# The D·u term of a state-space layer: from a VectorE instruction to an accumulating DMA

**Profile.** How to read it: one execution, slowest core, us unless ns; L and a number is a source line. 1 busy time by engine, 2 the same in 40 slices (tenths; PEclk the granted TensorE clock), 3 DMA queues, 4 the chain that set the end, 5 groups by cost and what they waited for, 6 DMA issues and landing times.

```text
span 1574.1 us, 17157 instructions
## 1 busy us (share of the span) xinstructions
PE 1273.4 (81%) x4966; PEld 922.0 (59%) x4966; DVE 1301.1 (83%) x1571; ACT 886.1 (56%) x1948; POOL 1197.2 (76%) x626
## 2 busy tenths in 40 slices
PE   3874563988979988988878997999978898889977
PEld 2641121765667747766756766775766576646546
DVE  6699875698879987999988986998889897977834
ACT  4642352584757656575757665775747374545532
POOL 0544888786898869887997779887988789896840
PEclk8586886899999979999989998999999998979989
DMA  4774443775496728685676748784868559455640
GB/s 165 263 268 146 161 147 106 267 256 175 144 317 208 244 89 268 232 259 164 201 250 231 221 145 274 227 246 148 256 224 251 181 172 302 140 191 188 211 152 27
DMA packets 129790, 319.50 MB, mean 203 GB/s; under 512 B 14984, under 2 KB 29712, under 8 KB 119200
## 3 DMA queue, kind: packets, MB, share of 16 engines
q1 hardware_dynamic: 112224, 272.91, 50.8%
q0 software_dynamic: 11328, 35.66, 9.5%
q10 hardware_dynamic: 6144, 9.83, 1.8%
HBM read 259.75 MB, written 39.71 MB: 190 GB/s over the span
## 4 chain that ended last, share of the span: by engine, by line
PE 28%; issue 22%; POOL 21%; DVE 11%; DMA 5%; ACT 4%; SPq 1%; DVEq 0%; ACTq 0%; POOLq 0%
PE prod L997 23%; POOL hxc L737 8%; DVE state L1382 7%; POOL dbu L726 7%; DMA xs<-slot_x 4%; POOL slot_x L713 3%; PE prod L1049 1%; PE prod L1184 1%; PE prod L1002 1%; PE prod L1185 1%; DVE hxc L1350 1%; ACT state L804 1%; POOL hxc L743 1%; DVE prod L1426 1%; DVE late L1452 1%
## 5 line engine op out<-in xcount | busy, mean ns | idle before, releaser
L1382 DVE TENSOR_TENSOR_SCAN state<-state,carry,dbu 128x512 f32<-128x512 f32 x512 | 657.1, 1283 | 117.3 <-ACT state L804 79.0
L726 POOL TENSOR_TENSOR dbu<-dtu,bb 128x1024 f32<-128x1024 f32 x256 | 624.9, 2444 | 52.8 <-DVE state L1382 45.9
L737 POOL TENSOR_TENSOR hxc<-hxc 128x1024 f32<-128x1024 f32 x155 | 370.2, 2388 | 176.1 <-DVE hxc L1350 176.1
L804 ACT ACTIVATE state<-dt,par 128x512 f32<-128x512 f32 x512 | 352.7, 692 | 73.9 <-DVE hxc L1350 58.8
L1350 DVE TENSOR_TENSOR hxc<-state,cb 128x512 f32<-128x512 f32 x512 | 353.4, 690 | 36.2 <-DVE state L1382 0.5
L997 PE MATMUL prod<-late 128*128 128x256 f32 x1136 | 276.0, 401 | 21.6 <-issue 20.9
L997 PE MATMUL prod<-xsT,late 128*128 128x256 f32 (+1 forms) x1280 | 269.7, 365 | 20.7 <-issue 8.8
L997 PEld LDWEIGHTS prod<-late 128*128 128x128 f32 x1136 | 233.3, 208 | 59.7 <-issue 32.0
L997 PEld LDWEIGHTS prod<-xsT,late 128*128 128x128 f32 x1280 | 225.5, 195 | 69.7 <-issue 32.3
L1049 PE MATMUL prod<-hxc,ident 128*128 128x512 f32 x212 | 123.4, 715 | 69.1 <-DVE hxc L1350 57.8
L802 ACT COPY carry<-state 128x1 f32<-128x1 f32 x384 | 61.0, 159 | 200.1 <-DVE hxc L1350 192.0
(11 more groups left out here) (166 smaller groups left out, 1318.4 us busy)
## 6 DMA issues: line engine op xcount, KB each, us to landing
bb<-bc_rows SPq DMA_DIRECT2D x256, 256.0 KB, 5.8
cb<-bc_rows SPq DMA_DIRECT2D x256, 256.0 KB, 4.8
late<-moe SPq DMA_DIRECT2D x40, 1028.0 KB, 5.1
late<-moe SPq DMA_DIRECT2D x40, 1024.0 KB, 6.3
hxc<-hxc POOLq DMA_DIRECT2D x36, 512.0 KB, 7.9
slot_x<-xc SPq DMA_DIRECT2D x18, 512.0 KB, 6.0
xs<-slot_x SPq DMA_DIRECT2D x31, 256.0 KB, 6.5
slot_y<-ys ACTq DMA_DIRECT2D x31, 256.0 KB, 5.2
```

The costliest lines, as they stand in the source:

```text
L726: nc.gpsimd.tensor_tensor(dbu[:, v % 3, :, :], dtu[:, n % 2, 2 * h:2 * h + 2, :], b, ALU.mult).then_inc(dbu_ready, 1)
L737: nc.gpsimd.tensor_tensor(hxc[:, to, :, :], hxc[:, to, :, :], hxc[:, piece, :, :], ALU.add).then_inc(summed, 1)
L804: nc.scalar.activation(state[:, k % STATES, :], dt[:, (2 * n + h) % 3, k % 2, :], ACT.Exp, scale=par[:, P_ALOG + col(k):P_ALOG + col(k) + ...
L1382: nc.vector.tensor_tensor_scan(state[:, k % STATES, :], state[:, k % STATES, :], dbu[:, v % 3, c, :], carry[:, n % 2, col(k):col(k) + 1], ...
```

**Old kernel.**

| what | value |
|---|---|
| time, median of 3 runs | 1577.09 us (1577.0 to 1577.52) |
| the profiled execution's own time, and its span | 1575.95 us, 1574.1 us |
| granted TensorE clock, mean | 0.9 of full speed |
| busy: PE, DVE, ACT, POOL | 1273.4, 1301.1, 886.1, 1197.2 us (81, 83, 56, 76%) |
| DVE busy, tenths in 40 slices | 6699875698879987999988986998889897977834 |
| PE busy, tenths in 40 slices | 3874563988979988988878997998978898889977 |
| POOL busy, tenths in 40 slices | 0544888786898869887997779887988789896840 |
| ACT busy, tenths in 40 slices | 4642352584755656757575665775747374545532 |
| `hxc<-hxc` DMA, issued by POOL | 36 of 512 KB, median 7.9 us from issue to landing |

**Computes.**

```python
xn = layernorm(x)                                   # x: 2 x 2048 x 256
xz = rms(xn) @ in_proj_w.T;  u, z = split(xz)       # 512 channels each
u = silu(conv4(u) + conv_b)
dt, B, C = softplus(...), ..., ...                  # 16 states
h[t] = h[t-1] * exp(dt[t] * A) + (dt[t] * u[t]) * B[t]
y[t] = sum over the 16 states of h[t] * C[t]
y = (y + u * D) * silu(z)                           # the term that the change moves
s = xn + y @ out_proj_w.T
s = s + silu(rms(s) @ mlp_w1.T) @ mlp_w2.T
g = silu(mixture of 8 experts, top 2, of xn)        # 256 -> 1024 -> 256
out = x + s * g
```

**Modification.** In blocks 1 to 6 the two YE instructions of each half are gone. ScalarE instead multiplies `xc` (u) by D in place, two instructions in each half ("DU", from step 4 of the block and step 36), after GpSimd has read `xc` for dt·u. GpSimd issues one more DMA in each half ("DLINK", 8 steps later), which adds the scaled `xc` into the buffer of the half's first group once that group is summed; the first LINK of the half waits until it has landed. The gate's second instruction reads the sum in `hxc` in place of `xc`, and the buffer is free after the gate. Blocks 0 and 7 keep YE.

```diff
+DU_AT, DU_LINK = 4, 12
...
     for n in range(NB):
+        if 0 < n < NB - 1:
+            for h in range(2):
+                out[n * BASE_STEP + DU_AT + 32 * h].append(("C", "DU%d" % h, n))
+                out[n * BASE_STEP + DU_LINK + 32 * h].append(("Y", "DLINK", 2 * n + h))
         for name, at in STEPS_C.items():
+            if 0 < n < NB - 1 and name[:2] == "YE":
+                continue
...
+        def gated(eng, r):
+            n, h = divmod(FIRST_UNIT[FIRST_GROUP[r]] // NS, 2)
+            read_out(eng, ("C", "Z%d" % (2 * h), n))
+            read_out(eng, ("C", "Z%d" % (2 * h + 1), n))
...
                 elif kind == "Y" and name == "LINK":
                     group_summed(pool, i)
                     group_added(pool, i - 1)
+                    if Y_CHAIN[i][1] == 1 and Y_CHAIN[i][0] in WHOLE:
+                        pool.wait_ge(du_linked, 16 * WHOLE.index(Y_CHAIN[i][0]) + 16)
...
+                elif kind == "Y" and name == "DLINK":
+                    n, h = divmod(i, 2)
+                    r = whole_of(n, h)
+                    group_summed(pool, FIRST_GROUP[r])
+                    pool.wait_ge(du_scaled, 2 * WHOLE.index(r) + 2)
+                    pool.dma_start(flat3(hxc[:, HX_OF[FIRST_UNIT[FIRST_GROUP[r]]][0], :, :]),
+                                   flat3(xc[:, n % 2, 2 * h:2 * h + 2, :]), accum_op=ALU.add).then_inc(du_linked, 16)
...
+                elif kind == "C" and name[:2] == "DU":
+                    h = int(name[2])
+                    act.wait_ge(dtu_ready, 2 * i + h + 1)
+                    for c in (2 * h, 2 * h + 1):
+                        nc.scalar.mul(xc[:, i % 2, c, :], xc[:, i % 2, c, :], par[:, P_D + c:P_D + c + 1]).then_inc(du_scaled, 1)
...
-                        if chain in WHOLE:
-                            group_added(dve, LAST_GROUP[chain])
-                            y, taken = hxc[:, HX_OF[(2 * i + c // 2) * NS][0], c % 2, :], (y_whole, 1)
...
-                        chain = Y_CHAIN[Y_UNIT[(2 * i + c // 2) * NS][0]][0]
-                        if chain in WHOLE:
-                            dve.wait_ge(y_whole, 2 * WHOLE.index(chain) + c % 2 + 1)
+                        r, y = whole_of(i, c // 2), xc[:, p, c, :]
+                        if r is None:
+                            read_out(dve, ("Y", "SUM%d" % (c % 2), 2 * i + c // 2))
                         else:
-                            read_out(dve, ("Y", "SUM%d" % (c % 2), 2 * i + c // 2))
-                        nc.vector.scalar_tensor_tensor(out=xc[:, p, c, :], in0=xc[:, p, c, :], scalar=0.5,
+                            group_added(dve, LAST_GROUP[r])
+                            y = hxc[:, HX_OF[FIRST_UNIT[FIRST_GROUP[r]]][0], c % 2, :]
+                        nc.vector.scalar_tensor_tensor(out=xc[:, p, c, :], in0=y, scalar=0.5,
                                                        in1=bank(key), op0=ALU.mult, op1=ALU.mult).then_inc(*is_free(key))
```

More of the change, by code:

```diff
@@ L152, in y_buffers @@
                 back.append((2 * v + (14 if place else 6), table[FIRST_UNIT[FIRST_GROUP[r]]][0], ("y_acc", accs_until(r)) if r not in WHOLE else
-                             ("y_whole", 2 * WHOLE.index(r) + 2)))
+                             ("y_gated", r)))
     return table
@@ L454, in mamba_moe @@
         y_acc = sem("y_acc")
-        y_whole = sem("y_whole")
+        du_scaled = sem("du_scaled")
+        du_linked = sem("du_linked")
         x1_in = sem("x1_in")
@@ L523, in normed, with whole_of @@
             eng.wait_ge(xn_ready, (g + 1) * NT)
+        def whole_of(n, h):
+            r = Y_CHAIN[Y_UNIT[(2 * n + h) * NS][0]][0]
+            return r if r in WHOLE else None
+        def gated(eng, r):
+            n, h = divmod(FIRST_UNIT[FIRST_GROUP[r]] // NS, 2)
+            read_out(eng, ("C", "Z%d" % (2 * h), n))
+            read_out(eng, ("C", "Z%d" % (2 * h + 1), n))
         def group_added(eng, q):
@@ L1344, in product @@
                         group_added(dve, what[1])
-                    elif what and what[0] == "y_whole":
-                        dve.wait_ge(y_whole, what[1])
+                    elif what and what[0] == "y_gated":
+                        gated(dve, what[1])
                     elif what:
@@ L1412, in chore @@
                         key = ("Y", "SUM%d" % (c % 2), 2 * i + c // 2)
-                        chain = Y_CHAIN[Y_UNIT[(2 * i + c // 2) * NS][0]][0]
-                        if chain in WHOLE:
-                            group_added(dve, LAST_GROUP[chain])
-                            y, taken = hxc[:, HX_OF[(2 * i + c // 2) * NS][0], c % 2, :], (y_whole, 1)
-                        else:
-                            dve.wait_ge(y_acc, accs_until(Y_CHAIN[Y_UNIT[(2 * i + c // 2) * NS + NS - 1][0]][0]))
-                            y, taken = bank(key), is_free(key)
+                        dve.wait_ge(y_acc, accs_until(Y_CHAIN[Y_UNIT[(2 * i + c // 2) * NS + NS - 1][0]][0]))
                         nc.vector.scalar_tensor_tensor(out=xc[:, p, c, :], in0=xc[:, p, c, :],
-                                                       scalar=par[:, P_D + c:P_D + c + 1], in1=y,
-                                                       op0=ALU.mult, op1=ALU.add).then_inc(*taken)
+                                                       scalar=par[:, P_D + c:P_D + c + 1], in1=bank(key),
+                                                       op0=ALU.mult, op1=ALU.add).then_inc(*is_free(key))
                     elif name[0] == "Z":
@@ L1428, in chore @@
                         dve.wait_ge(z_silu, i * DC + c + 1)
-                        chain = Y_CHAIN[Y_UNIT[(2 * i + c // 2) * NS][0]][0]
-                        if chain in WHOLE:
-                            dve.wait_ge(y_whole, 2 * WHOLE.index(chain) + c % 2 + 1)
-                        else:
-                            read_out(dve, ("Y", "SUM%d" % (c % 2), 2 * i + c // 2))
-                        nc.vector.scalar_tensor_tensor(out=xc[:, p, c, :], in0=xc[:, p, c, :], scalar=0.5,
+                        r, y = whole_of(i, c // 2), xc[:, p, c, :]
+                        if r is None:
+                            read_out(dve, ("Y", "SUM%d" % (c % 2), 2 * i + c // 2))
+                        else:
+                            group_added(dve, LAST_GROUP[r])
+                            y = hxc[:, HX_OF[FIRST_UNIT[FIRST_GROUP[r]]][0], c % 2, :]
+                        nc.vector.scalar_tensor_tensor(out=xc[:, p, c, :], in0=y, scalar=0.5,
                                                        in1=bank(key), op0=ALU.mult, op1=ALU.mult).then_inc(*is_free(key))
```

**After the run.** Change in run time: -3.0%.

The kernel after the change takes 1529.17 us (median of 4 runs, 1526.3 to 1534.65) against 1577.05 us before in the same runs (1574.31 to 1577.52): a ratio of 0.970, 95% interval 0.9674 to 0.9725, or 48 us less. The profiled execution took 1529.59 us, with a span of 1527.8 us. The forecast had been 1558 us.

What follows compares the result with a forecast made beforehand. The prediction held that no engine alone bounds the kernel in blocks 1 to 6. It took 1577 us, less 25 us gained, plus 6 us for added work: 1558 us, with 1532 to 1578 us at 8 in 10.

Steps and rivals of the forecast that it cites:

- What would leave VectorE (63.9 us): In blocks 1 to 6, the 24 removed YE instructions hold VectorE for 63.9 us, all of which leaves it.
- What share of it reaches the end (four tenths): Of the 63.9 us leaving VectorE in blocks 1 to 6, four tenths, 25 us, shorten the kernel.
- What was given back: Without stalls, TensorE's expert products and GpSimd's adds return some of the 63.9 us as VectorE waits for the decay.
- What the chain of waits said: In blocks 1 to 6 the chain that ended last passes through TensorE, GpSimd and VectorE in turn.
- The cost of the added work (6 us): ScalarE's 24 multiplications (17 us) and GpSimd's 12 DMA issues (10 us) add about 6 us to the kernel.
- The feared way to the other side: GpSimd waits at the first LINK for DLINK, 3 us in 12 halves, 36 us: 1594 us; slower by over 0.2% 0.15.

**Why the prediction was wrong on the size.**

The main cause: the 24 VectorE instructions that the change removes (YE, u·D + sum) had both tensor operands in SBUF, and 19 of them stood still, for up to 8.4 us beyond their plain 0.74 us, until a GpSimd instruction ended, the longest ones until GpSimd ran out of work. These stalls, 46 of the 63.9 us that the 24 held VectorE, lay on the path that sets the end. Moving one operand to PSUM, with every instruction left in place, took the 24 from 63.9 to 17.8 us and the kernel from 1578.24 to 1535.41 us: 42 us by the ratio, where the whole change brought 48. With the 24 instructions put back into the changed kernel, both operands in SBUF, it took 1581.54 us.

**What would leave VectorE (63.9 us): right.** VectorE's busy time fell by 59.4 us. The record of a YE overlaps those of its neighbours by about 0.1 us at each end, so this is the same amount. The stalls were more widespread than the one pair that the prediction read, where the first took 6.71 and the second 0.73 us: in seven of the twelve halves both of a pair stalled.

**What share of it reaches the end (four tenths): wrong, and this is the step that failed.** The prediction held that the other engines catch up during a stall, and that the time comes back afterwards as waits for the decay. The stalls reached the end almost whole: 42.0 us of 46.1, about nine tenths. The plain 17.8 us of the instructions gave 8 us at most that the medians show: without the YE and without the work that replaced them the kernel took 1527.07 us, against 1535.41 with the YE free of stalls. That is near the four tenths, but the intervals of the two overlap, and they differ in the new order of the gate too. One factor was put on a sum of two unlike things.

One thing stays open in the size. The granted TensorE clock, mean of the profiled execution, was 0.900 of full speed before, 0.911 after the change and 0.908 with the addend in PSUM, and TensorE was busy 15.6 and 14.6 us less for the same 4966 matmuls. No run separates what this gave from what the stalls gave directly, or shows that the clock rose because of them.

**Why a stall is not caught up here.** This is read from the traces and was not tested by a run. ScalarE and GpSimd have little work for the scan that does not need VectorE's next result: three state tiles, three input tiles, a few sum buffers. In the 6.71 us stall that ended at 644.19 us GpSimd ran three instructions and then waited 3.83 us for VectorE. In the 9.13 us stall that ended at 816.51 us ScalarE did one decay and one activation for the gate and then waited 7.30 us:

```profile
808.40 0.69 ACT L804 ACTIVATE state<-dt,par 128x512 f32<-128x512 f32 x1
809.25 0.60 ACT L889 ACTIVATE th<-prod 128x512 f32<-128x512 f32 x1 [0.16 <-PE prod L997]
817.15 0.16 ACT L802 COPY carry<-state 128x1 f32<-128x1 f32 x1 [7.30 <-DVE hxc L1350]
```

These lines are ScalarE's timeline of the kernel before. TensorE did go on: it was busy 30.6 of the 35.4 us of the five longest stalls. Over the whole kernel GpSimd's adds waited 176.1 us for VectorE before the change and 117.6 us after it (a line of each page):

```profile
L737 POOL TENSOR_TENSOR hxc<-hxc 128x1024 f32<-128x1024 f32 x155 | 370.2, 2388 | 176.1 <-DVE hxc L1350 176.1
L756 POOL TENSOR_TENSOR hxc<-hxc 128x1024 f32<-128x1024 f32 x155 | 376.9, 2432 | 117.7 <-DVE hxc L1383 117.6
```

On this reading VectorE's gapless stretch after a stall, which the prediction took for recovered time, was no more than the few tiles that had been made ready meanwhile.

**What was given back.** The prediction let 38 us come back as waits. The scan's waits rose by 9 us, from 117.3 to 126.3 us, and all of VectorE's idle time by 13.1 us. That TensorE would weigh more once the stalls were gone was right (its share of the chain rose from 28% to 42%), but it took back little.

**What the chain of waits said.** The prediction read the shares of TensorE, GpSimd and VectorE and passed over the second largest entry, 22% "issue". At 807.71 us that entry holds 8.73 us in which VectorE stood in a stalled instruction. The stall was on the chain, under a name that does not say so. Stalled YE fill only 37 of the 343 us of that entry, though, so its 22% was no measure of them, and its fall to 10% after the change is not theirs alone.

**The cost of the added work (6 us): not seen, though not excluded.** The prices were near right, 0.72 us for a multiplication and 0.85 us for an issue, and little of them reached the end: without this work the kernel took 1527.07 us against 1529.17, with overlapping intervals.

**The feared way to the other side, GpSimd standing at the first LINK for the new DMA: it did not happen.** The transfer landed in 6.0 to 9.2 us (median 7.0), and the first LINK was issued 9.9 to 10.4 us after the transfer's issue, about the 11 us that the prediction gave it. No wait of GpSimd in the trace after names it.

**The mechanism.** A page of the Trainium skill, "SBUF — State Buffer", section "Who interferes with whom", says that a VectorE instruction with two SBUF inputs contends with a GpSimd instruction that reads SBUF, since its second input comes through a read interface that the two engines share, and that one with at most one SBUF input, outside VectorE's two-port modes, does not. The runs agree: 2.66 us with the sum in SBUF, 2.76 us with another SBUF operand, 0.74 us with one in PSUM. The section "SBUF: two separate sides" of the same page says that whichever of two such instructions starts first keeps the shared ports for its whole length while the other is blocked. Here VectorE was held through three GpSimd instructions in succession in the 6.71 us stall, so one instruction of 2.4 us is not a bound for it. That GpSimd is what holds the YE rests on the traces and on this page, and not on a run with GpSimd's instructions moved: all 19 stalls ended 0.54 to 0.56 us after a GpSimd instruction, and the five YE that met none took 0.73 or 0.74 us. The prediction saw the stall and the price in PSUM, but did not ask what held VectorE, and so did not see that its 63.9 us were two things: 46 us of stall and 17.8 us of work.

**What to carry to other kernels.**

When instructions of one kind and size have a mean far above their cheapest, here 2.66 against 0.74 us, look up what the other engines do at the moment when the long ones end; on VectorE, count the operands in SBUF first. Price the stall and the plain work apart: here the stalls came out nearly whole (42 of 46 us), while the plain work of the same instructions, on an engine that is only one of several at eight or nine tenths, gave about half at most (8 of 17.8 us, not clear of the noise). Two ways out were measured here: the addend in PSUM (0.74 us each in place of 2.66), and the addition in an accumulating DMA (0.85 us of GpSimd for each issue).

**What the runs showed of the hardware that was not expected.**

- A VectorE instruction with both tensors in SBUF can be passed by GpSimd several times. It was held for 6.71 us through three GpSimd instructions that followed one another without a gap, and let go only when GpSimd ran out of work; all 19 stalled ones ended 0.54 to 0.56 us after the end of a GpSimd instruction, 11 of them where GpSimd then had a gap.
- In eight cases VectorE got in between two GpSimd instructions that followed one another, and the second of these took 2.84 or 2.85 us, against means of 2.44 and 2.39 us for those groups (L726, L737). Which of the two happened can be told from GpSimd's records: at the 11 boundaries where VectorE was passed, the next GpSimd record begins 0.12 to 0.45 us before the last one ends; at the eight where it got in, 0.03 to 0.07 us. The trace with the addend in `xc` splits the same way (0.28 to 0.43 against 0.03 to 0.06 us). Why this is so is not shown.
- The long stalls (5.06 to 9.13 us) all fell in the second half of a block, five of the six halves there, while the first halves had 1.2 and 2.3 us. At those steps GpSimd also prepares the next block's input (L756), which stands in the run of instructions in the windows shown.
- The length of these stalls differs from one trace to another: with the same 24 instructions back in the changed kernel they held VectorE 56.4 us in place of 63.9, in the fastest of that kernel's runs (1566.4 us; eight others took up to 1587.5). Whether it varies from run to run or from build to build is not shown.
